# Residual and statistics of tile 14 moved ahead of the one-hots of tile 13, and the one-hot product of tile 13 moved behind the logits of tile 14

## The diff under test

On TensorE the one-hot product `place(13)` no longer follows the projection of tile 15; it now follows the logits of tile 14. On VectorE the two residual steps of tile 14 move ahead of `collect(12)` and the two one-hot steps of tile 13, and the shift of tile 14 follows these directly, so that both residual steps of tile 15 stand behind it. Nothing is added or removed.

```diff
@@ TensorE
             place(12)
             for half in range(2):
                 out_project(b, half)
-            place(13)
             pe.wait_ge(s_shl, B)
             up_first(0, 0, sh_gu_hi, sh_gu_lo)
             turn(a)
             up_second(0, 0, sh_gu_hi, sh_gu_lo)
             logits(a)
+            place(13)
             up_third(0, 0, sh_gu_hi, sh_gu_lo)
             turn_shared(1)
             turn(b)
@@ VectorE
             dve.drain()
             dve.sem_inc(s_hidden, 2)
+            residual(a, 0)
+            residual(a, 1)
             collect(12)
             hot(13, 0)
             hot(13, 1)
-            residual(a, 0)
-            residual(a, 1)
+            shift(a)
             residual(b, 0)
-            shift(a)
             residual(b, 1)
             shift(b)
             collect(13)
```

## The computation

```python
x = x + ga * attention(h)                    # h = layernorm(x) * (1 + ca) + sa
h = layernorm(x) * (1 + cb) + sb             # these rows feed router, experts and shared MLP
logits = h @ router_weight.T                 # 64 experts
scores = sigmoid(logits); sc = scores + e_bias
# the best 4 of 8 groups, then the best 8 experts of each token
pos = cumsum(one_hot(flat_e)) - one_hot(flat_e)     # place of a token within its expert, up to CAP = 256
y = (silu(buf @ w_gate) * (buf @ w_up)) @ w_down    # buf: the 256 rows of each expert
x = x + gb * (scatter(y * weights) + shared_mlp(h))
```

## Where the time went without the edit

| | before |
|---|---|
| median of 3 executions | 1233.43 us (1232.62 to 1235.02) |
| profiled execution, its own time | 1238.0 us |
| its span in the trace | 1236.3 us |
| TensorE busy (matmuls) | 1167.2 us, 94% |
| VectorE busy | 972.8 us, 79% |
| ScalarE busy | 760.9 us, 62% |
| GpSimd busy | 494.3 us, 40% |
| mean granted TensorE clock, share of full speed | 0.984 |

### One profiled run, no edit

One profiled execution on the slowest core, in us unless ns is written; L12 is line 12 of the kernel. 1 busy time (PEld: TensorE's weight loads), 2 busy tenths in 40 slices (PEclk: granted clock), 3 DMA queues, 4 the chain that ended last, 5 costly groups with the idle time before them and its releaser, 6 DMA issues.

```text
span 1236.3 us, 25538 instructions
## 1 busy us (share of the span) xinstructions
PE 1167.2 (94%) x8905; PEld 879.1 (71%) x8905; DVE 972.8 (79%) x1881; ACT 760.9 (62%) x1507; POOL 494.3 (40%) x375
## 2 busy tenths in 40 slices
PE   8988999999999989999998999999999999999996
PEld 4455556555565655555556899999999999999982
DVE  4678776756657888785767888989989999999976
ACT  3456555556665634465664477787778777778741
POOL 1122112112122211200100147887888778878740
PEclk9999999989999999999999999999999999999998
DMA  9470000000000000003003079999999999999988
GB/s 348 162 310 1 2 18 2 10 9 2 15 10 10 9 1 22 1 10 113 23 18 125 25 226 289 302 299 296 301 300 295 303 294 295 306 294 296 295 228 285
DMA packets 77167, 189.95 MB, mean 154 GB/s; under 512 B 11496, under 2 KB 12136, under 8 KB 76832
## 3 DMA queue, kind: packets, MB, share of 16 engines
q1 hardware_dynamic: 46704, 116.27, 27.4%
q0 software_dynamic: 28672, 71.32, 23.7%
q10 hardware_dynamic: 1712, 1.32, 0.3%
HBM read 136.36 MB, written 52.51 MB: 153 GB/s over the span
## 4 chain that ended last, share of the span: by engine, by line
PE 72%; DVE 13%; DVEq 4%; ACT 3%; issue 3%; DMA 3%; SPq 0%; POOL 0%; POOLq 0%; ACTq 0%
PE ps L1322 22%; PE ps L1361 12%; PE ps L1141 8%; PE ps L1308 5%; PE ps L1171 4%; PE ps L1126 4%; PE ps L1054 4%; PE ps L1086 4%; DVE nmax L1604 3%; PE ps L1111 2%; PE ps L1026 1%; DMA wq<-in_wq_t 1%; PE ps L1158 1%; PE ps L1189 1%; ACT probs L832 1%
## 5 line engine op out<-in xcount | busy, mean ns | idle before, releaser
L723 POOL DMA_INDIRECT acc_dram<-y,slots x128 | 248.9, 1945 | 77.4 <-issue 49.3
L1604 DVE TENSOR_REDUCE nmax<-ps 128x1 f32<-128x512 f32 (+3 forms) x304 | 191.3, 656 | 94.7 <-PE ps L1090 52.4
L832 ACT ACTIVATE probs<-ps 128x512 f32<-128x512 f32 (+1 forms) x320 | 159.0, 554 | 87.0 <-PE ps L1126 86.0
L674 POOL TENSOR_SCALAR_AFFINE_SELECT probs<-probs 128x512 f32<-128x512 f32 x64 | 44.1, 689 | 375.7 <-ACT probs L832 375.7
L708 POOL DMA_INDIRECT xg<-h_dram,slots x128 | 130.6, 1020 | 85.2 <-DVE slots L1795 41.3
L1086 PE MATMUL ps<-kpad,qpT 128*128 128x512 f32 (+3 forms) x384 | 146.1, 449 | 15.5 <-DVE nmax L1604 13.4
L1322 PE MATMUL ps<-x_hi,e_gu_hi 128*112 128x256 f32 (+1 forms) x768 | 120.2, 279 | 0.0
L1126 PE MATMUL ps<-qT,kT 98*128 98x512 f32 (+1 forms) x320 | 115.0, 437 | 5.0 <-ACT probs L832 4.8
L1322 PE MATMUL ps<-x_hi,e_gu_lo 128*112 128x256 f32 (+1 forms) x768 | 119.7, 278 | 0.0
L1806 DVE TENSOR_TENSOR e_gu_lo<-e_gu,e_gu_hi 128x1408 fp32r<-128x1408 f32 x64 | 103.9, 1623 | 8.1 <-issue 7.0
L1322 PE MATMUL ps<-x_lo,e_gu_hi 128*112 128x256 f32 (+1 forms) x768 | 109.9, 279 | 0.0
(11 more groups left out here) (238 smaller groups left out, 2374.6 us busy)
## 6 DMA issues: line engine op xcount, KB each, us to landing
e_gu<-in_gate_up SPq DMA_DIRECT2D x64, 704.0 KB
e_d<-in_w_down SPq DMA_DIRECT2D x64, 224.0 KB
acc_dram<-h SPq DMA_DIRECT2D x2, 4608.0 KB, 25.9
e_d<-in_w_down SPq DMA_DIRECT2D x64, 128.0 KB
wmod_b<-in_wmod SPq DMA_DIRECT2D x2, 2048.0 KB, 23.8
xg<-h_dram SPq DMA_DIRECT2D x16, 256.0 KB, 4.8
acc_a<-acc_dram SPq DMA_DIRECT2D x8, 512.0 KB, 10.9
acc_b<-acc_dram SPq DMA_DIRECT2D x8, 512.0 KB, 7.8
```

Source lines behind the costliest of these rows:

```text
L723: pool.indirect_dma_start(out=acc_dram[a], out_offset=bass.IndirectOffsetOnAxis(ap=slots[:, at:at + 1], axis=0), in_=y[e % 2][:, h, :], in ...
L832: act.activation(probs[:, n % PROBS, 2 * pr:2 * pr + 2, off:CW], unit_bank(2 * n + pr)[:, :, off:CW], ACT.Exp).then_inc(s_exp, 1)
L1604: dve.tensor_reduce(nmax[:, 1 if lo else 0, first:first + heads], max_view(n, heads, hi - lo), AX.X, ALU.max, negate=True).then_inc(s_max, 1)
```

## Forecast, written ahead of the run

It took the relay up to the expert slots as dependent work and the expert loop as bound by TensorE (94% busy). 3.0 us earlier less about 1.0 paid back gives 1233.4 - 2.0 = 1231.4 us, range 1229.3 to 1233.4.

## On the chip

| | before | after |
|---|---|---|
| median of 13 executions of each, run together | 1234.35 us (1232.11 to 1238.12) | 1232.20 us (1230.00 to 1233.67) |
| profiled execution, its own time | 1238.0 us | 1233.43 us |
| its span in the trace | 1236.3 us | 1231.7 us |

The account below looks back on a forecast made before the run.

Parts of the forecast that it names:

- both steps of the sum: Before the last routing: tile 14's shifted rows come 3.0 us earlier; the moved one-hot product pays about 1.0 us back.
- the wait vanishes: TensorE's 2.3 us wait for VectorE before the turn of tile 14 goes, as the first shared products also end near 659.0.
- The count: VectorE from 652.7: residual and statistics 2.8 us, collecting and one-hots about 1.9, shift passes 1.6, ending at 659.0 to 659.1.
- Tile 15's rows don't limit: Tile 15's rows come only 1.4 us earlier, at 664.1, but TensorE needs them after its next turn at 664.8.
- The prediction's relay from tile 14 to tile 15: VectorE finishes rows, TensorE turns them and forms logits, ScalarE takes the exponential; after tile 15 likewise, VectorE runs the last routing.
- The prediction's other way: Later waits for loads or a VectorE order swallow the gain, the product delays the third shared product: 1 us later; slower 0.04.

## Looking back

### Why the prediction was right

It said 1231.4 us from 1233.4, a gain of 2.0 us. Timed together, the kernel before took 1234.35 us and the changed one 1232.20 us; by the ratio the gain is 1.2 to 3.5 us. In the traces, from the start of tile 15's projection to the start of the last routing, it is 1.82 us. The size is not luck, for both steps of the sum came out: 2.76 us won where 3.0 were counted, 0.94 paid back where 1.0 were. How near the absolute time came says less, since the kernel before measured 0.95 us more in these runs than the 1233.4 us that the sum started from.

- **The main cause: the rows of tile 14 reach TensorE 2.76 us earlier.** The prediction counted 3.0 us. TensorE's wait for them fell from 2.3 to 0.4 us, and its turn of tile 14 moved from 8.66 to 5.90 us after the start of tile 15's projection. With the shift of tile 14 alone put back behind tile 15's first residual step, the turn came at 7.61 us and the routing gained 0.15 us instead of 1.82. So both moves on VectorE count, and the larger share, 1.71 of 2.76 us, came from the step that no longer stands before the shift.
- **A small term was mis-sized: "the wait vanishes".** 0.39 us of it stayed. The count gave VectorE's residual and statistics of tile 14 2.8 us; from 649.91 to the end of the last statistic at 653.01 it is 3.10 us, because that statistic started 0.57 us after the aggregation before it (652.29 to 652.86), against 0.26 us at the same two lines in the trace before (658.44 to 658.70). All four kernels that start with the residual of tile 14 show 0.57 us there, both with VectorE's old order 0.26 us. But the old order has a pause of the same kind elsewhere: ahead of the residual of tile 14 VectorE stood idle for 0.52 us without a wait that the profile shows (656.07, "issue"), against 0.17 us ahead of the same step of tile 15. The prediction's terms held no such pause; the new order has one, at another place. What causes it isn't settled. The shared products in front of the turn ended at 656.08, the rows were done at 656.40 and the turn began at 656.46, so VectorE's rows, not TensorE, still end last there.
- **TensorE's part of the change wins nothing itself, but VectorE's part needs it.** The prediction said that without the product TensorE is ready when the rows come. With VectorE's new order alone, the product left in front of the first shared products, the routing gained 1.05 us: the later one-hots reach the product late, TensorE waited 1.2 us for them, and tile 14, finished at 5.85 us, was turned at 7.63 us. With TensorE's new order alone the routing came 2.25 us later than before; of that the product is 0.9 us, and a lower TensorE clock an estimated 1.3 us (see the last section).
- **The one-hot product costs 0.92 us behind the logits of tile 14; the prediction counted about 1.0.** With the product moved further, behind the logits of tile 15, and its collection moved into VectorE's wait for the exponential, the routing came another 0.92 us earlier (16.51 against 17.43 us), and the turn of tile 14 stayed where it was.
- **Tile 15's rows don't limit: right, with more room than the count shows.** They were ready 0.46 us before their turn (661.58 against 662.04), and behind that turn TensorE stood idle for another 0.77 us until ScalarE had rounded the shared rows (`x_hi`). The prediction's relay from tile 14 to tile 15 left this link out: the chain goes from the third shared product through the turn of the shared rows and ScalarE's rounding to the shared products ahead of tile 15's logits, and not through the turn of tile 15.
- **What is won at the routing arrives at the first gather, and by the times at the end.** The prediction's other way, later waits that swallow the gain, did not come about up to the gather: from the routing to it both traces took 32.5 us. From there to the end they took 531.1 and 531.2 us, but in six traces of this study that stretch varies between 529.2 and 531.2 us, so the end is shown by the times (1.2 to 3.5 us), not by these two. That TensorE bounds the expert loop was argued from 94% busy time and not tried by itself; from 750 to 1100 us TensorE's matmuls fill 100% of both traces, which fits.

The time itself can't carry the finer verdicts: 35 executions of the kernel before lay between 1230.79 and 1238.41 us, and two traces that differ by 4.6 us differ by 1.8 us where the change acts. The intervals of three of the four experiments contain what their distances say; with TensorE's order alone the distance says 2.25 us later and the interval ends at 2.2 us, so the size of that loss in other executions is open. Of the four only the kernel with the product off the path is faster than before beyond its interval.

### What to carry to other kernels

When a step of engine A is awaited by engine B, look for everything of A that stands ahead of it and isn't awaited yet, and count B's readiness beside it: here VectorE's order alone brought 1.05 us at the routing, and only with the product out of TensorE's way 1.82. A product that is moved behind the awaited step can still lie on the path to the next one; look for a stretch further on where its consumer waits anyway (here worth another 0.92 us). For effects of a few tenths of a per cent measure a distance between two instructions in the trace, from an origin that the change doesn't move, and use the time as a check.

### What the runs showed of the hardware

With TensorE's new order alone (VectorE's as before), TensorE stood idle for 3.18 us before the turn of tile 14, and for the next 3 us its granted clock was 0.50 instead of 1.00: 1.2 instead of 2.4 GHz. This cost an estimated 1.3 us (2.25 us of delay less the product's 0.92), more than the product that the experiment was about; it was seen in one trace. With idle times of 2.27 us (before) and 2.16 us (the shift of tile 14 late) at the same place the clock stayed at 1.00. The Trainium skill, page "TensorE: Matmul & The Clock Gate", section "Part 1: The HAM clock gate", says that the array is throttled by default, and that activity releases it to the full clock; this trace agrees, with 0.50 behind the idle stretch and 1.00 again from 663 us.
